# A state-space layer with routed experts on one core: another order of the prologue

**Profiler page.** The page is one execution under the profiler, slowest core; times in us unless marked ns, Lnnn a source line. Parts: engine busy times, 40 slices in busy tenths (PEclk is TensorE's granted clock), DMA queues, the critical chain, the costliest instruction groups (busy, mean ns, idle before and its releaser), DMA issues. The chain is left out here.

```text
span 409.8 us, 4667 instructions
## 1 busy us (share of the span) xinstructions
PE 286.8 (70%) x1399; PEld 199.7 (49%) x1414; DVE 285.0 (70%) x442; ACT 189.2 (46%) x361; POOL 265.5 (65%) x227
## 2 busy tenths in 40 slices
PE   7796699477676858584463997673488999998100
PEld 4454455354563544473343452232477888887100
DVE  2499799989999999889999899985001122111146
ACT  1444867575644694655543444644023223332005
POOL 4505579985878799878989785894700444556640
PEclk9996899969989668968555899898599999999655
DMA  7050168653133143122113111001152333321173
GB/s 220 3 208 16 37 179 248 186 164 114 54 107 102 54 134 108 64 87 80 54 58 122 65 64 53 0 15 39 46 136 60 111 110 120 105 69 36 39 205 102
DMA packets 30408, 38.68 MB, mean 94 GB/s; under 512 B 3606, under 2 KB 21979, under 8 KB 30384
## 3 DMA queue, kind: packets, MB, share of 16 engines
q1 hardware_dynamic: 26960, 33.19, 26.5%
q0 software_dynamic: 2304, 4.24, 3.1%
q10 hardware_dynamic: 1120, 0.97, 0.8%
HBM read 28.01 MB, written 10.69 MB: 94 GB/s over the span
## 5 line engine op out<-in xcount | busy, mean ns | idle before, releaser
L1209 POOL TENSOR_TENSOR product<-state,c_wide 128x1024 f32<-128x1024 f32 x64 | 149.8, 2344 | 54.1 <-DVE state L1413 34.8
L894 ACT ACTIVATE psum<-dt,a_neg 128x512 f32<-128x512 f32 x124 | 85.2, 689 | 100.7 <-DVE state L1413 97.5
L566 PE MATMUL psum<-ident,product 128*128 128x128 f32 x384 | 65.9, 329 | 37.4 <-POOL product L1209 37.0
L566 PEld LDWEIGHTS psum<-ident,product 128*128 128x128 f32 x384 | 55.5, 171 | 54.1 <-POOL product L1209 48.6
L1413 DVE TENSOR_TENSOR_SCAN state<-psum,carry,drive 128x512 f32<-128x512 f32 x64 | 79.8, 1271 | 2.0 <-ACT psum L894 1.8
L1392 DVE TENSOR_TENSOR drive<-dtu,psum 128x1024 f32<-128x1024 f32 x64 | 76.7, 1198 | 4.5 <-PE psum L552 3.5
L1413 DVE TENSOR_TENSOR_SCAN state<-psum,drive 128x512 f32<-128x512 f32 x64 | 75.6, 1210 | 2.9 <-ACT psum L894 2.7
L1329 POOL DMA_INDIRECT result_rows<-state,result_at x40 | 38.9, 973 | 52.2 <-DVE state L1641 40.2
L1284 POOL DMA_INDIRECT slot_rows<-sent,scatter_at x32 | 32.6, 1017 | 10.9 <-issue 6.6
L770 PE MATMUL psum<-product,fc_sb 128*128 128x320 f32 x128 | 36.2, 436 | 2.1 <-DVE product L1622 1.1
L1618 DVE TENSOR_SCALAR tags<-c_wide 128x10 f32<-128x10 f32 x8 | 1.3, 164 | 46.3 <-PE psum L758 34.3
(11 more groups left out here) (225 smaller groups left out, 402.9 us busy)
## 6 DMA issues: line engine op xcount, KB each, us to landing
c_wide<-c_rows SPq DMA_DIRECT2D x32, 512.0 KB, 4.0
slot_rows<-blank SPq DMA_DIRECT2D x8, 325.0 KB, 4.6
c_wide<-slot_rows SPq DMA_DIRECT2D x8, 325.0 KB, 3.2
result_rows<-zeros SPq DMA_DIRECT2D x8, 256.0 KB, 5.1
fc_sb<-in_c_fc SPq DMA_DIRECT2D x8, 256.0 KB
proj_sb<-in_c_proj SPq DMA_DIRECT2D x8, 256.0 KB
c_wide<-result_rows SPq DMA_DIRECT2D x8, 256.0 KB, 5.6
x_tok<-in_x SPq DMA_DIRECT2D x4, 256.0 KB, 6.5
```

The costliest lines, as they stand in the source:

```text
L566: last = nc.tensor.matmul(y_part(j, d), product[:, i, d, j * P:(j + 1) * P], ident[:, :], is_transpose=True, start=False, stop=True, skip_ ...
L894: nc.scalar.activation(psum[:, A_BANK + d, :], dt[:, q % 2, d, :], ACT.Exp, scale=a_neg[:, n:n + 1]).then_inc(decay_ready, 1)
L1209: nc.gpsimd.tensor_tensor(product[:, U % PRODUCTS, channels, :], state[:, U % RING, channels, :], wide, ALU.mult).then_inc(product_ready, 1)
```

**Old kernel.**

| | before |
|---|---|
| median of three runs | 408.38 us (406.46 to 408.59) |
| profiled execution | 411.53 us, span 409.8 us |
| PE busy | 286.8 us (70%) |
| DVE busy | 285.0 us (70%) |
| POOL busy | 265.5 us (65%) |
| ACT busy | 189.2 us (46%) |

**Reference program.**

```python
xz = x @ W_in;  x_in, z = split(xz)                  # 256 channels each
u  = silu(causal_depthwise_conv(x_in, 4 taps) + conv_b)
B, C = split(u @ W_x)                                # 16 states each
dt = softplus(u @ W_dt + b_dt)
h_t = exp(dt_t * A) * h_(t-1) + (dt_t * u_t) * B_t   # over 1024 tokens, per channel and state
y_t = sum_n h_t[n] * C_t[n];  y = (y + u * D) * silu(z)
x = layernorm(x + y @ W_out)
x = layernorm(x + moe(x))                            # 8 experts, top 2, capacity 640 each
```

**Patch.**

- TensorE: eight warm-up products instead of five, two of them behind the turn of x of chunk 0; the turn of chunk 2's x moves ahead of the products of u; dt of half 0 is finished ahead of B, C.
- ScalarE: the first tap of the convolution's half 1 moves here from VectorE; silu of u's half 0 goes ahead of silu of z; the copy of B, C to `bc_sb` and the copy of x of chunk 3 move here from VectorE.
- VectorE: max(dt, 0) and the finishing of dt and dt*u for half 0 go ahead of the split of B, C; half 1 follows it.

```diff
+            def warm(count):
+                for _ in range(count):
+                    nc.tensor.matmul(psum[:, Y_BANK, 0:P], ident[:, :], ident[:, :], start=True, stop=True)
+            warm(6)
             turn_x(0)
+            warm(2)
...
             turn_x(1)
-
+            turn_x(2)
...
             pe.wait_ge(w_x4_ready, 1)
-            for k in range(DT):
-                pe.wait_ge(u_ready, k + 1)
-                if k == 0:
-                    pe.wait_ge(z_ready, DT)
...
-                if k == 0:
-                    turn_x(2)
+            pe.wait_ge(u_ready, 1)
+            for r in range(DT):
+                part_dt(r, 0)
+            pe.wait_ge(z_ready, DT)
+            part_bc(0)
+            pe.wait_ge(u_ready, 2)
+            part_dt(0, 1).then_inc(dt_projected, 1)
+            part_bc(1).then_inc(bc_projected, 1)
+            part_dt(1, 1).then_inc(dt_projected, 1)
             turn_x(3)
...
+            act.wait_ge(vectors_loaded, 16 * 2)
+            act.wait_ge(in_projected, 2)
+            nc.scalar.activation(u[:, 1, 0:CH], psum[:, Y_BANK + 1, :], ACT.Identity, scale=conv_w_sb[:, 1, PAD:PAD + 1],
+                                 bias=conv_b_sb[:, 1:2]).then_inc(first_tap, 1)
+            activate_u(0)
             activate_z()
-            activate_u(0)
             copy_x(1)
             copy_x(2)
             activate_u(1)
...
                 nc.scalar.activation(soft[:, d, :], soft[:, d, :], ACT.Ln, bias=1.0).then_inc(soft_ready, 1)
+                if d == 0:
+                    act.wait_ge(first_bc_cast, 1)
+                    nc.scalar.activation(bc_sb[:, :], psum[:, B_BANK + 1, :], ACT.Copy).then_inc(bc_rows_ready, 1)
+            copy_x(3)
...
+            def cast_bc():
+                dve.wait_ge(bc_projected, 1)
+                nc.vector.tensor_copy(bc_parts[:, 0:CH], psum[:, B_BANK + 1, :]).then_inc(first_bc_cast, 1)
...
             convolve(0)
             convolve(1)
+            relu(0)
+            cast_bc()
+            finish_dt(0)
             split_bc()
-            copy_x(3)
+            relu(1)
+            finish_dt(1)
```

More of the change, by code:

```diff
@@ L227, in layer_program @@
         w_in_x_loaded = sem("w_in_x_loaded")
+        first_tap = sem("first_tap")
+        first_bc_cast = sem("first_bc_cast")
         x_loaded = [sem(f"x_loaded{q}") for q in range(NQ)]
@@ L499, in project_dt @@
                 return last
-            for _ in range(5):
-                nc.tensor.matmul(psum[:, Y_BANK, 0:P], ident[:, :], ident[:, :], start=True, stop=True)
+            def warm(count):
+                for _ in range(count):
+                    nc.tensor.matmul(psum[:, Y_BANK, 0:P], ident[:, :], ident[:, :], start=True, stop=True)
+            warm(6)
             turn_x(0)
+            warm(2)
             pe.wait_ge(w_in_x_loaded, 16)
@@ L509, in _, with part_dt, part_bc @@
             turn_x(1)
-            pe.wait_ge(w_x4_ready, 1)
-            for k in range(DT):
-                pe.wait_ge(u_ready, k + 1)
-                if k == 0:
-                    pe.wait_ge(z_ready, DT)
[L517 to L526, removed]
-                if k == 0:
-                    turn_x(2)
+            turn_x(2)
+            def part_dt(r, k):
+                return nc.tensor.matmul(psum[:, A_BANK + r, :], w_dt_sb[:, k, r * P:(r + 1) * P], u[:, k, 0:CH],
+                                        start=(k == 0), stop=(k == DT - 1))
+            def part_bc(k):
+                return nc.tensor.matmul(psum[:, BC_BANK, :], w_x4[:, k, :, :].rearrange("p a b -> p (a b)"), u[:, k, 0:CH],
+                                        start=(k == 0), stop=(k == DT - 1))
+            pe.wait_ge(w_x4_ready, 1)
+            pe.wait_ge(u_ready, 1)
[7 more added lines that the diff above has]
+            part_dt(1, 1).then_inc(dt_projected, 1)
             turn_x(3)
@@ L855, in _ @@
             act.preload_act_table_set("natural_log_exp_and_others")
-            act.wait_ge(vectors_loaded, 16 * 2)
             nc.scalar.activation(a_exp[:, :], a_log_sb[:, :], ACT.Exp).then_inc(act_step, 1)
@@ L1357, in convolve @@
                 rows = psum[:, Y_BANK + d, :]
-                chain(nc.vector.tensor_scalar(u[:, d, 0:CH], rows, conv_w_sb[:, d, PAD:PAD + 1], conv_b_sb[:, d:d + 1], ALU.mult, ALU.add))
+                if d == 0:
+                    chain(nc.vector.tensor_scalar(u[:, d, 0:CH], rows, conv_w_sb[:, d, PAD:PAD + 1], conv_b_sb[:, d:d + 1], ALU.mult, ALU.add))
+                else:
+                    dve.wait_ge(first_tap, 1)
                 for s in range(1, D_CONV):
@@ L1364, in convolve, with relu, finish_dt @@
                 last.then_inc(conv_done, 1)
+            def relu(d):
+                dve.wait_ge(first_abs, d + 1)
+                nc.vector.tensor_scalar(dt[:, 0, d, :], psum[:, A_BANK + d, :], b_dt_sb[:, d:d + 1], 0.0, ALU.add, ALU.max).then_inc(first_relu, 1)
+            def finish_dt(d):
+                dve.wait_ge(soft_ready, d + 1)
+                dve.wait_ge(first_relu, d + 1)
+                nc.vector.tensor_tensor(dt[:, 0, d, :], dt[:, 0, d, :], soft[:, d, :], ALU.add).then_inc(dt_ready, 1)
+                dve.wait_ge(dt_ready, d + 1)
+                nc.vector.tensor_tensor(dtu[:, 0, d, :], dt[:, 0, d, :], u[:, d, 0:CH], ALU.mult).then_inc(dtu_ready, 1)
+            def cast_bc():
+                dve.wait_ge(bc_projected, 1)
+                nc.vector.tensor_copy(bc_parts[:, 0:CH], psum[:, B_BANK + 1, :]).then_inc(first_bc_cast, 1)
             def split_bc():
                 at = slice(0, CH)
[L1368 to L1371, removed]
+                dve.wait_ge(first_bc_cast, 1)
                 dve.wait_ge(bc_rows_ready, 1)
@@ L1543, in place_weights @@
                 nc.vector.tensor_tensor(sent[:, :, tiles, ROW_WEIGHT], weight[:, :, :], kept_of(q), ALU.mult).then_inc(w_taken[bank], 1)
[L1545 to L1553, removed]
             drives(0)
```

**Forecast.** VectorE was taken to bound the loop, so an earlier start shortens the kernel: 2.7 + 1.3 = 4.0 us off 408.4 gives 404.4, and a little for faster x products 404.2 us; range 401.8 to 406.4.

**After the run.** The kernel now needs 1.1% less time.

The changed kernel took 403.12 us (median; 402.63 to 405.07) against 408.58 us for the kernel before, timed beside it (406.46 to 409.42): a ratio of 0.9885, 95% interval 0.9856 to 0.9914. In a later set of runs the two stood at 403.46 and 408.36 us, 0.9878 (0.9853 to 0.9904). The profiled execution of the changed kernel took 402.95 us. That of the kernel before, 411.53 us, was longer than all the timed runs beside it, so the two spans (409.8 and 401.2 us) are not subtracted here. What made that one execution long lies behind the loop: from the loop's end to its last instruction it took 132.7 us, against 129.2 to 130.6 us in all the other traces.

The account below looks back on a forecast made before the run.

Parts of the forecast that it names:

- The wait of ScalarE: Prologue: with chunk 2's x turned earlier, silu of half 1 starts at about 15.1 instead of 17.84, 2.7 us earlier.
- The warm-up products: TensorE's prologue: three more may cost 0.2 us or make the x products faster; neither counted, a little allowed.
- Two copies off VectorE: VectorE before the first drive: copies to `bc_sb` and of chunk 3's x, 0.69 us each, go to ScalarE; 1.3 us off.
- Order within VectorE's list: VectorE before the first drive: finishing half 0 first fills VectorE while softplus of half 1 runs; no size given.
- A loop that begins earlier ends earlier by as much: Loop to about 290 us: VectorE, busy 240.64 of 260 us, bounds it, so an earlier start carries through, tail included.
- The way to the other side: Tail: granted clock falls from 0.86 to 0.80 over 84.5 us of TensorE work, costing 6.3 us, giving 410.7; slower 0.04.

Follow-up runs that it names:

- GpSimd ran its split: Changed kernel with the three split instructions of B, C on GpSimd and ScalarE's two A_log instructions behind softplus: 404.47 us, ratio 0.9917.
- The kernel with five and two warm-ups: Changed kernel with the split on GpSimd, A_log instructions behind softplus, and five instead of six warm-ups ahead of the turn of x: 403.71 us, ratio 0.991.

**Why the prediction was right.**

The forecast was 404.2 us from 408.4, by an earlier loop; measured were 403.1 us from 408.6, a ratio of 0.9885 (0.9856 to 0.9914). The main cause is that the scan loop begins 5.31 us earlier, its first scan at 24.60 instead of 29.91 us, and VectorE, which limits the loop (busy 234.77 of its 247.39 us), then works through it in the same time (247.39 us against 247.19). When the loop of the changed kernel was held back by seven VectorE products that nobody reads, so that it began at 29.74 us, the kernel took 409.13 us, 1.0014 (0.9998 to 1.0031) of the kernel before: to within about 1 us, the whole gain hangs on that start. The mechanism was the one that was forecast; the start was forecast to move by 4.0 us, and the sizes of the terms were not all right.

- *The wait of ScalarE (forecast 2.7 us).* The forecast said that silu of u's half 1 stood behind a copy of x whose turn came too late on TensorE. That was so: with that turn moved alone in the kernel before, silu began at 14.90 instead of 17.84 us and the first scan came 2.64 us earlier. In the full change silu began 4.57 us earlier, at 13.27.
- *The warm-up products (forecast nothing, or a little).* This term was mis-sized. The two products of x took 1.96 instead of 3.75 us, so the convolution began 0.93 us and z's products 1.74 us earlier, and the copies of x that silu of half 1 stands behind came earlier with z. Without the three more warm-ups the changed kernel took 405.9 us, its first scan came 2.09 us later and silu of half 1 began at 15.29 us (0.24 of both because x came later in that execution): close to the 15.1 us at which the forecast, which left the warm-ups out, had put it. They are thus most of the 1.8 us between 15.1 and 13.27.
- *Two copies off VectorE (forecast 1.3 us).* Put back, they moved the first scan by 1.0 us (1.3 us after allowing for a prologue that began 0.24 us earlier there) and the time by 2.0 us. In the change itself the instructions that VectorE runs in a row up to the first drive became 1.07 us shorter.
- *Order within VectorE's list (forecast without a size).* With cast and split of B, C ahead of half 0's dt again, VectorE waited 1.26 us for ScalarE's copy and the first scan came 1.05 us later, 0.16 of it from a convolution that began later in that execution. The tap of the convolution given back to VectorE, and z's silu put first, moved the first scan by 0.88 us, 0.2 of it from a prologue that began later in that execution; the rest is the tap, for which ScalarE then waited 1.19 us.
- *A loop that begins earlier ends earlier by as much.* True of the change as a whole, not of each part. The median less the time of the first scan in the trace is 378.7 us for the kernel before and 378.5 and 378.8 us for the changed kernel in its two sets of runs, but 379.2 to 381.2 us for each of the eleven kernels that hold only a part of the change or vary it: these gained 0.7 to 2.9 us less in time than at the start. The turn moved alone made the loop begin 2.64 us earlier and the median not at all shorter (0.9995, 0.9971 to 1.0019); the warm-ups alone made it begin 1.88 us earlier for 0.2% of the time. Their loops were 1.15 and 1.47 us longer in the trace. The forecast left this out, and no run shows why the changed kernel is spared; that the time came out near the mark owes something to chance.
- *The way to the other side (a lower granted clock in the tail).* It did not happen: the clock was 0.88 after 290 us instead of 0.86, and 0.86 instead of 0.85 from the end of the loop on.

**What to carry to other kernels.**

Ahead of a loop that one engine limits, the prologue is a chain across engines: read from the trace which instruction stands idle for which, and look at whether an engine's program order makes an urgent instruction stand behind one that waits (2.9 us here, for a copy that nobody needed soon). Price a chain at both ends: a term that looks like dressing, such as warm-up products in a gap of TensorE, counted for about 2 us of the loop's start here, because everything behind it moved. And measure the start of the loop and the time apart, since a gain of one or two us at the start can be lost inside the loop.

**What the runs showed of the hardware that was not expected.**

**TensorE's products in the prologue.** In the kernel before, and again in the changed kernel without the extra warm-ups, the two products of x took 3.75 us; with two warm-up products put into the 0.88 us in which TensorE stood idle ahead of them they took 1.96 us, a factor of 1.9, as between the levels of 1.2 and 2.4 GHz. Of the three traces with that gap left empty two show 3.75 us and one 3.42; of the eleven with it filled eight show 1.96 us, the others 2.27, 2.29 and 2.64. The granted clock of the rows is 1.00 in both kernels from 0 to 12 us, so that column does not show it; the durations do. The Trainium skill, TensorE: Matmul & The Clock Gate, What's actually happening, says that the default state of the array is the half rate and that activity releases it; the durations here agree, the granted clock in the rows does not.

**The same loop, 247 to 249 us long.** Step by step the loops of the kernels run alike, and part in a few steps by 0.3 to 1 us. One such place, the same step in the changed kernel and in the one without the extra warm-ups. The changed kernel, TensorE and VectorE:

```profile
152.50 0.38 PE L560 MATMUL psum<-bc_parts,selector 128*128 128x512 bf16 x1
...
152.92 1.22 DVE L1428 TENSOR_TENSOR drive<-dtu,psum 128x1024 f32<-128x1024 f32 x1
```

Without the extra warm-ups:

```profile
155.37 0.63 PE L559 MATMUL psum<-bc_parts,selector 128*128 128x512 bf16 x1
...
156.04 1.22 DVE L1427 TENSOR_TENSOR drive<-dtu,psum 128x1024 f32<-128x1024 f32 x1 [0.61 <-PE psum L559]
```

The windows over these steps, 149.35 to 160.80 and 151.99 to 163.92 us, the granted clock third from the end, of the changed kernel and of the other:

```profile
149.35:160.80 11.45, 9.82 (x46) 6.01 (x46) 11.32 (x11) 5.81 (x13) 10.37 (x7) 0.87 0.28 95
```

```profile
151.99:163.92 11.93, 10.37 (x46) 6.28 (x46) 11.32 (x12) 5.82 (x13) 10.35 (x7) 0.83 0.30 98
```

Where TensorE was granted less (0.83 against 0.87), the product that spreads B took 0.63 instead of 0.38 us and VectorE, the limit, waited 0.61 us for it: the three steps took 11.93 instead of 11.45 us. VectorE's waits ahead of drives over the whole loop, of the changed kernel and of the kernel before with the warm-ups alone (us in total, times, longest):

```profile
DVE drive L1428 <- PE psum L560: 3.4, 3, 1.9
DVE drive L1428 <- remote: 0.7, 1, 0.7
```

```profile
DVE drive L1396 <- PE psum L556: 5.9, 6, 1.9
```

The table gives the first kind for every kernel. With the second kind added (waits that the profile puts down to a releaser it calls remote), the waits ahead of drives are 3.8 to 4.4 us in the four traces whose loop took 247.0 to 247.4 us, 4.8 us in the three where it took 247.8 to 247.9, and 5.5 to 5.9 us in the seven where it took 248.3 to 248.9. So these waits go with the length of the loop; that the clock makes them is read from the step above, and no run changed the clock alone. What stays open is why the clock falls in other steps from kernel to kernel, and why the early turn alone lost all of its 2.64 us in the median, of which its trace accounts for 1.15 us.

**VectorE beside GpSimd.** A 128x512 product of two SBUF operands takes VectorE 0.69 us, and took 1.08 and 1.53 us while GpSimd ran its split. GpSimd's cast ended at 20.54 us (19.93 + 0.61) and VectorE's sum at 21.09 (20.01 + 1.08); GpSimd's last instruction at 22.10 and VectorE's product at 22.65: each time VectorE ended 0.55 us behind GpSimd, as if its work had begun only about then. The kernel with five and two warm-ups repeats it (1.06 and 1.53 us). The Trainium skill, SBUF — State Buffer, SBUF: two separate sides, says that VectorE instructions with two SBUF inputs and GpSimd instructions that read SBUF share a port pair by an exclusive lock; these two rows agree.
